# One encoder layer in 32-slot steps: another slot table, products in pairs, full-height second key passes, a later weight preparation, and the rounded inner values copied by ScalarE

## The chip, the cores and the metric

The kernel runs on one core of a Trainium2 chip. The metric is the time of one execution on the device in microseconds (us); lower is better. The engines are named as in the profile: PE (TensorE; PEld is its weight load), DVE (VectorE), ACT (ScalarE), POOL (GpSimd) and SP (SyncE, which only issues DMAs here; SPq is its queue).

## The reference

Sixteen batches of 512 tokens with 256 features go through one layer, all in float32:

```python
x = x + attention(layernorm(x))          # 8 heads, low-rank queries and keys (32 columns), softmax over 512 keys
x = x + ffn(layernorm(x))                # relu(y @ Wq1.T + b1) @ Wq2.T + b2, 1024 inner values
# Wq = clip(round(W / (mean|W| + eps)), -1, 1)
```

Query and key weights can be multiplied together beforehand, so a score is a product over 32 latent columns, plus rotary and bias parts. The kernel keeps float32 accuracy by splitting a value into a rounded part (fp32r, which the PE reads fast) and a lower part, the difference.

## The kernel before

The work is a software pipeline of **steps**, one for each batch, numbered s from -2 to 17; steps 2 to 13 are a hardware loop, unrolled by two. Step s does five things side by side: the first layer norm, projections and keys of batch s + 2 (the "A tasks"), the key maxima of batch s + 1 (the second half; its last LEAD score blocks belong to batch s + 2), the softmax and value products of batch s, the output projection O, second layer norm T and the first half of the inner layer (H0 to H3) of batch s - 1, and H4 to H7 and the output rows Y0 to Y3 of batch s - 2 (the "F tasks").

Each step has 32 **slots**, and every engine walks them in order; nothing reorders them. Each engine waits on semaphores at the places where it needs another's result. In a slot the PE does, in this order: one score block (bST, line 898), the slot's A task if there is one, one block for the maxima (bMX, line 910), the slot's F task, and then row sums (`sums`, L872 and L874) or value products (`product`, L883) if their slot has come. The block of slot n for the maxima is number n + LEAD of the batch, so the first block of the next batch comes in slot 32 - LEAD. It waits there for `ks_in[0]`, which counts the 13 DMAs that bring the keys of heads 0 to 3.

These keys are made by task G0: PE (two passes, L945 and L946, into bGA), ACT rounds (`gst`, L600), DVE makes the lower part (`gst`, L766). Then SP issues 12 DMAs `KS<-gst` (L371), an output row, `gscr<-grow` (L410, the result of task GB, to HBM), another output row, the load of the residual x (L421), and `KS<-gscr` (L375), which waits for `gscr<-grow` to have landed. G1 and SP's lines 393, 375 and 371 do the same for heads 4 to 7.

Tables place all this: TASKS_A and TASKS_F give the PE's and ACT's slots, V_AT the DVE's (slot, and 0 or 1 for before or after its reduction L694), S_AT the slots of the layer norms on ACT, G_AT those of POOL. ST and MX are two PSUM banks each, used in turn; the F tasks share one bank, bGF. Block n of the scores waits for exponential n - 2.

A task H is four PE passes into bGF (L980 and L981), the relu on ACT (`hid`, L612), a rounding cast on DVE (`hh`, L781) and, on POOL, the lower part (`hl`, L449; in the last steps DVE, L784). Y reads all eight hh and hl.

Of the kernel before, what the change touches and what calls it, by code (L numbers as in the profile page):

```python
# [5 lines left out]
F32 = mybir.dt.float32  # L6
# [5 lines left out]
P = 128  # L12
# [6 lines left out]
TASKS_A = {1: "G1", 3: "V", 9: "X0", 11: "X1", 13: "K", 16: "G0", 18: "GB", 30: "R"}  # L19
TASKS_F = {0: "H4", 2: "H5", 4: "H6", 6: "H7", 8: "O0", 10: "O1", 12: "Y0", 14: "Y1", 16: "Y2", 18: "Y3",  # L20
           20: "T0", 22: "T1", 24: "H0", 26: "H1", 28: "H2", 30: "H3"}
LEAD = 4


V_AT = {"LT1": (1, 0), "rec1": (1, 1), "H4": (2, 0), "back1": (2, 0), "un1": (2, 1), "G1": (3, 0),
# [5 lines left out]

S_AT = {"ln a": 7, "ln b": 8, "ln2 a": 17, "ln2 b": 18}
G_AT = {"pow": 6, "pow2": 14, "b2": 19, "battn": 29, "H4": 3, "H5": 5, "H6": 7, "H7": 9, "H0": 27, "H1": 29, "H2": 31,
# [28 lines left out]
def layer_kernel(nc, x, W_DQ, b_DQ, W_UQ, b_UQ, W_DKV, b_DKV, W_UK, b_UK, W_UV, b_UV, W_QR, b_QR, W_KR, b_KR,  # L62
# [22 lines left out]
    with ctx:  # L85
# [14 lines left out]
        ones32 = sb("ones32", [P, 32])  # L100
        neghalf = sb("neghalf", [P, NT])
# [48 lines left out]
        w1n = Ef[:, 0:2048].rearrange("p (n d) -> p n d", n=NF)  # L150
        w2n = Ef[:, 2048:4096].rearrange("p (n f) -> p n f", n=KD)
        wo = Ef[:, 4096:6144].rearrange("p (h n) -> p h n", h=H)
        wuq = Ef[0:DC, 6144:7168]
        wuk = Ef[0:DC, 7168:8192]
        Sf = esum[:, :, :].rearrange("p h s -> p (h s)")
        wuv = Sf[0:DC, 0:1024]
        LQ = Sf[:, 1024:1288].rearrange("p (h c) -> p h c", h=H)
        RK = Sf[:, 1288:1544].rearrange("p (h c) -> p h c", h=H)
        uvT = Sf[:, 1544:1800].rearrange("p (h c) -> p h c", h=H)
        X0f = x2[0][:, :, :].rearrange("p t d -> p (t d)")  # L160
        AF = X0f[:, 0:GCOLS]
        buv = X0f[:, 264:520].rearrange("p (h c) -> p h c", h=H)
        bsum = X0f[:, 520:776]
        bkT = X0f[:, 776:784]
        bqk = X0f[:, 784:792]
        ones128 = X0f[:, 792:920]
        gsum = X0f[:, 920:922]
        gcol = X0f[:, 922:924]
        grec = X0f[:, 924:926]
        negmagic = X0f[:, 926:927]  # L170
        X1f = x2[1][:, :, :].rearrange("p t d -> p (t d)")
        wqr = X1f[0:DC, 0:256]
        bot = X1f[:, 256:512]
        brow = X1f[0:H, 512:896].rearrange("h (k p) -> h k p", k=3)
        b1row = X1f[0:H, 896:1024]
        wabs = hid[:, :, :].rearrange("p f s -> p (f s)")
        onehot = un[0:H, :, :].rearrange("k g s -> k (g s)").rearrange("k (h p) -> k h p", h=H)

# [7 lines left out]
        TURN = (U, GF, ST[1], ST[0])  # L186
# [5 lines left out]
        w_f1 = sem("w_f1")  # L192
        w_f2 = sem("w_f2")
# [64 lines left out]
        N_QK, N_QR, N_K, N_F2, N_O = 4, 2, 8, 3, 4  # L258
# [72 lines left out]
        def _(sp):  # L331
# [19 lines left out]
            at = loads(w_f1)  # L351
            at(w1n, W1.rearrange("(n p) d -> p n d", p=P))
# [12 lines left out]
            at(bot, b_O.rearrange("(a n) -> a n", a=1).broadcast_to([P, D]))  # L365

# [16 lines left out]
            def step(st):  # L383
# [29 lines left out]
                if st.sm:  # L413
                    if not st.full and s == 0:
                        sp.wait_ge(su_act, 12)
                        sp.wait_ge(su_dve, 7)
                        sp.wait_ge(su_pe, 12)
                        sp.wait_ge(aw_done, 1)
# [12 lines left out]
        def _(pool):  # L431
# [5 lines left out]
            g.memset(ones128, 1.0).then_inc(cst, 1)  # L437
            g.memset(neghalf[:, :], -0.5).then_inc(o_sent[1], 16)
            g.memset(ones32[:, :], 1.0).then_inc(o_sent[0], 16)
            g.memset(negmagic, -MAGIC).then_inc(cst, 1)  # L440
            for i in range(2):
                g.memset(shift[i][:, :, 0:3 * DC].bitcast(F32), 0.0)
                g.memset(shift[i][:, :, 3 * DC:KM].bitcast(F32), 1.0).then_inc(cst, 1)
            pool.wait_ge(cst, 6)
# [575 lines left out]
```

## Time and profile before

| | us |
|---|---|
| median of three runs (range) | 1064.28 (1063.12 to 1064.98) |
| the profiled execution | 1064.33 |
| its span in the trace | 1062.1 |

| engine | busy, share of the span | of the steady step (60.33 us) |
|---|---|---|
| PE | 943.7 us, 89% | 56.06 us |
| DVE | 714.9 us, 67% | 43.68 us |
| ACT | 545.7 us, 51% | 32.78 us |
| POOL | 587.2 us, 55% | 37.48 us |

The trace is of the profiled execution, whose own time is 2.2 us more than its span, and which stands 0.05 us above the median of the runs. A row of the timeline gives start, duration, engine, line, operation and operands, and in brackets the idle time before it and what ended it. PE durations overlap, so the distance from one start to the next tells what an instruction costs.

### The profile page before, as it was taken

Reading aid. Unit: us, or ns where it says so; the run is one execution under the profiler, and the core shown is the slowest. Engines: PE = TensorE matmul, PEld = TensorE weight load, DVE = VectorE, ACT = ScalarE, POOL = GpSimd, SP = SyncE. Lnnn points to the kernel's source line nnn. Section 1 sums busy time; section 2 is a strip of 40 time slices with the busy share of each in tenths; the row PEclk is TensorE's granted clock in tenths of the full one; section 3 lists DMA queues with packets and bytes.
Section 4 is the critical chain, followed back from the end, with each engine's and each line's share of the span. In section 5 each row is a group of like instructions: output and inputs, shape, how many; then the busy total and the mean of one; then the engine's idle time right before and its main releaser. Section 6 shows DMA issues by size and latency. Waiting matters only on the chain.

```text
span 1062.1 us, 17255 instructions
## 1 busy us (share of the span) xinstructions
PE 943.7 (89%) x5034; PEld 566.4 (53%) x5034; DVE 714.9 (67%) x1361; ACT 545.7 (51%) x966; POOL 587.2 (55%) x450
## 2 busy tenths in 40 slices
PE   4487899899999989899998989999998989999897
PEld 2154344565656555465555555565655646564566
DVE  2366658767677676867677676767777676764364
ACT  2234446555555555646465555555465555646432
POOL 1003535737486674737576573747576473759550
PEclk9988989999999999999999999999999999999998
DMA  7212212112021213112131312202121311110100
GB/s 180 74 43 63 72 38 72 39 44 77 25 78 48 81 38 86 44 34 76 28 82 43 86 38 66 64 25 77 37 82 38 91 38 46 56 47 2 40 14 27
DMA packets 51927, 59.39 MB, mean 56 GB/s; under 512 B 9920, under 2 KB 37376, under 8 KB 51808
## 3 DMA queue, kind: packets, MB, share of 16 engines
q1 hardware_dynamic: 51872, 58.80, 20.4%
q14 instruction: 39, 0.32, 0.1%
q8 instruction: 16, 0.26, 0.1%
HBM read 21.28 MB, written 8.91 MB: 28 GB/s over the span
## 4 chain that ended last, share of the span: by engine, by line
PE 66%; DVE 16%; issue 6%; ACT 5%; SPq 2%; DMA 2%; POOL 1%; DVEq 0%; ACTq 0%; POOLq 0%
PE bMX L910 9%; PE bST L898 9%; PE bU L883 9%; PE bGF L989 5%; PE bGF L990 5%; PE bGF L980 4%; DVE shift L694 4%; PE bGF L981 3%; PE bL L872 3%; PE bGA L939 3%; PE bL L874 3%; PE bGF L968 3%; DVE hh L781 2%; SPq L371 2%; ACT xln L547 2%
## 5 line engine op out<-in xcount | busy, mean ns | idle before, releaser
L694 DVE TENSOR_REDUCE shift<-bMX 128x1 fp32r<-128x512 f32 x512 | 346.9, 687 | 179.1 <-PE bMX L910 176.0
L542 ACT ACTIVATE E<-bST 128x512 f32<-128x512 f32 x512 | 295.5, 595 | 282.5 <-PE bST L898 271.2
L910 PE MATMUL bMX<-KS,CQX 98*128 98x512 f32 x512 | 232.0, 457 | 35.9 <-DVE shift L694 21.2
L469 POOL TENSOR_TENSOR esum<-E 128x512 f32<-128x512 f32 x128 | 162.9, 1285 | 129.3 <-ACT E L542 127.6
L898 PE MATMUL bST<-CQS,KS 106*128 106x512 f32 x512 | 229.3, 450 | 0.0
L898 PEld LDWEIGHTS bST<-CQS,KS 106*128 106x128 f32 x512 | 97.5, 191 | 147.8 <-issue 70.5
L469 POOL TENSOR_TENSOR esum<-esum,E 128x512 f32<-128x512 f32 x128 | 163.5, 1289 | 22.5 <-ACT E L542 22.5
L449 POOL TENSOR_TENSOR hl<-hid,hh 128x512 fp32r<-128x512 f32 x116 | 152.9, 1328 | 22.3 <-DVE hh L781 22.3
L910 PEld LDWEIGHTS bMX<-KS,CQX 98*128 98x128 f32 x512 | 100.1, 197 | 85.8 <-DVE shift L694 50.6
L472 POOL TENSOR_TENSOR x<-x,b2row 128x1024 f32<-128x1024 f32 x16 | 38.3, 2395 | 191.4 <-ACT yln L555 191.4
L883 PE MATMUL bU<-E,V 128*32 128x512 f32 x1024 | 139.8, 618 | 0.0
L989 PE MATMUL bGF<-w2T,hh 128*128 128x256 f32 x464 | 116.4, 288 | 6.5 <-POOL hl L449 3.3
L612 ACT ACTIVATE hid<-bGF,b1col 128x512 f32<-128x512 f32 x119 | 81.9, 689 | 72.9 <-PE bGF L981 72.8
L990 PE MATMUL bGF<-w2T,hl 128*128 128x256 f32 x464 | 115.9, 287 | 0.0
L781 DVE CAST hh<-hid 128x512 fp32r<-128x512 f32 x128 | 99.5, 777 | 15.0 <-ACT hid L612 15.0
L980 PE MATMUL bGF<-yh,w1T 128*128 128x512 f32 x238 | 98.2, 413 | 12.0 <-DVE yl L778 10.4
L989 PEld LDWEIGHTS bGF<-w2T,hh 128*128 128x128 f32 x464 | 90.4, 195 | 9.3 <-issue 7.7
L981 PE MATMUL bGF<-yl,w1T 128*128 128x512 f32 x238 | 93.9, 395 | 0.0
L990 PEld LDWEIGHTS bGF<-w2T,hl 128*128 128x128 f32 x464 | 90.6, 195 | 2.3
L738 DVE STREAM_TRANSPOSE un<-bL 128x512 f32<-128x512 f32 x32 | 23.0, 718 | 60.6 <-PE bL L874 60.6
L980 PEld LDWEIGHTS bGF<-yh,w1T 128*128 128x128 f32 x238 | 44.9, 189 | 34.8 <-DVE yl L778 14.4
L968 PE MATMUL bGF<-M,un 128*128 128x256 f32 x248 | 59.6, 383 | 1.9 <-DVE un L748 1.6
(157 smaller groups left out, 1076.3 us busy)
## 6 DMA issues: line engine op xcount, KB each, us to landing
KS<-gst SPq DMA_DIRECT2D x384, 64.0 KB
xln<-in_L_attn_h_t SPq DMA_DIRECT2D x16, 512.0 KB, 4.2
x<-in_L_attn_h_t SPq DMA_DIRECT2D x16, 512.0 KB, 3.7
out<-ob SPq DMA_DIRECT2D x64, 128.0 KB, 1.7
CQS<-CQX SPq DMA_DIRECT2D x16, 192.0 KB, 2.5
E<-in_L_ffn_W SPq DMA_DIRECT2D x2, 1024.0 KB, 6.0
E<-in_L_attn_W_O SPq DMA_DIRECT2D x1, 1024.0 KB
gscr<-grow SPq DMA_DIRECT2D x16, 32.0 KB
```

The lines of the kernel that those rows point to most:

```text
L449: g.tensor_tensor(hl[:, f, :], hid[:, f % 4, :], hh[:, f, :], ALU.subtract).then_inc(hl_done, 1)
L469: g.tensor_tensor(esum[:, j, :], first, E[:, kt, j, :], ALU.add).then_inc(es_done, 1)
L542: a.activation(E[:, kt, j, :], ST[n % 2][:, :], ACT.Exp, scale=SCALE).then_inc(e_done, 1)
L694: v.reduce_max(shift[p][:, t, KM + head:KM + head + 1], MX[m % 2][:, :], AX.X).then_inc(mx_done, 1)
L781: v.tensor_copy(hh[:, i, :], hid[:, i % 4, :]).then_inc(hh_done, 1)
L883: last = mm(U[j * DC:(j + 1) * DC, :], V[p][:, kt, :], E[:, kt, j, :], start=(kt == 0), stop=(kt == NT - 1))
L898: mm(ST[n % 2][:, :], KS[st.par][:, gr * G + j, kt * P:(kt + 1) * P], CQS[st.par][:, :], start=True, stop=True).then_inc(st_full, 1)
L910: mm(MX[m % 2][:, :], CQX[p][:, t * P:(t + 1) * P], KS[p][0:KM, head, :], start=True, stop=True).then_inc(mx_full, 1)
L980: mm(bk[:, :], w1T[:, k, f], yh[:, k, :], start=(k == 0), stop=False)
L981: last = mm(bk[:, :], w1T[:, k, f], yl[:, k, :], start=False, stop=(k == KD - 1))
L989: mm(bk[:, 0:D], hh[:, f, q], w2T[:, f, :], start=(f == 0), stop=False)
L990: last = mm(bk[:, 0:D], hl[:, f, q], w2T[:, f, :], start=False, stop=(f == NF - 1))
```

## The change

- **Slots.** All tables are new and LEAD goes from 4 to 6. G0 moves from slot 16 to 18, GB from 18 to 20; with LEAD 6 the first block of the next batch stands in slot 26, not 28. H0 to H3 stand in slots 26, 28, 29 and 30 (before 24, 26, 28, 30), H4 to H7 in 2, 4, 6, 8 (before 0, 2, 4, 6).
- **Products in pairs.** Eight products in slots 1, 5, 9, ... become four pairs: in slots 8 and 24, and behind the sums in slots 0 and 16.
- **Key passes.** The second pass of a G task reads all 128 rows of A2 and T2, not 64; POOL zeroes the upper 64 rows of A2 once.
- **The rounded part.** `hh` is copied by ACT directly behind the relu, from `hid` in SBUF. DVE's cast is gone.
- **Preparation.** W1 and W2 are loaded in step -1 and not at the start; their scaling, clipping and transposes run in step 0, not in step -1; the output weights come earlier in step -1. Scratch tiles lie elsewhere. The add of battn moves from slot 29 to slot 1 of the next step on POOL.

```diff
-LEAD = 4
+LEAD = 6
-V_AT = {"LT1": (1, 0), "rec1": (1, 1), "H4": (2, 0), "back1": (2, 0), "un1": (2, 1), "G1": (3, 0),
-        "ln stats a": (3, 1), "H5": (4, 0), "ln stats b": (4, 1), "H6": (6, 0), "ln nmr": (7, 0), "H7": (8, 0),
+V_AT = {"LT1": (0, 1), "rec1": (0, 1), "back1": (1, 0), "un1": (1, 1), "G1": (2, 0), "H4": (3, 0),
+        "ln stats a": (4, 1), "H5": (5, 0), "ln stats b": (5, 1), "H6": (7, 0), "ln nmr": (7, 1), "H7": (9, 0),
...
+                if not st.full and s == -1:
+                    at = loads(w_f)
+                    at(w1n.rearrange("p (n d) -> p n d", n=NF), W1.rearrange("(n p) d -> p n d", p=P))
+                    for i in range(KD):
+                        at(w2n[i], W2[i * P:(i + 1) * P, :])
...
                     a.activation(hid[:, i % 4, :], bk[:, :], ACT.Relu, bias=b1col[:, i:i + 1]).then_inc(h_free, 1)
+                    act.wait_ge(h_free, b * NF + i + 1)
+                    a.activation(hh[:, i, :], hid[:, i % 4, :], ACT.Copy).then_inc(hh_done, 1)
...
                 elif kind == "H":
-                    dve.wait_ge(h_free, b * NF + i + 1)
-                    v.tensor_copy(hh[:, i, :], hid[:, i % 4, :]).then_inc(hh_done, 1)
...
                     if n == 0 and st.out:
                         sums(s - 1, 1)
+                        product(s - 1, 1 - st.par, 1, 2)
+                        product(s - 1, 1 - st.par, 1, 3)
                     if n == 16 and st.sm:
                         sums(s, 0)
-                    if n == 1 and st.out:
-                        product(s - 1, 1 - st.par, 1, NT - 1)
-                    if n >= 5 and n % 4 == 1 and st.sm:
-                        product(s, st.par, (n - 5) // 16, (n - 5) // 4 % NT)
+                        product(s, st.par, 0, 2)
+                        product(s, st.par, 0, 3)
+                    if n in (8, 24) and st.sm:
+                        product(s, st.par, n // 16, 0)
+                        product(s, st.par, n // 16, 1)
...
-                    last = mm(GA[:, :], A2[W:2 * W, c:c + P], T2[W:2 * W, :], start=False, stop=True)
+                    last = mm(GA[:, :], A2[:, c:c + P], T2[:, :], start=False, stop=True)
```

The PE in the loop, from task G0 to the first block of the next batch, before (bGA is the bank of the A tasks; the row with ks_in0 is the wait for the keys, the L980 rows ahead of it are H0 and H1):

```order
L945 MATMUL bGA<-T,A 128x512 [waits ga_free]
L946 MATMUL bGA<-T,A 128x512
...
L872 MATMUL bL<-esum,ones 32x512 [waits lt_done,e_done]
...
L974 MATMUL bGF<-ident,yln 128x128 [waits t_free]
...
L980 MATMUL bGF<-yh,w1T 128x512 [waits t_free]
...
L980 MATMUL bGF<-yh,w1T 128x512 [waits h_free]
...
L898 MATMUL bST<-CQS,KS 128x512 [waits e_done]
L908 ISA
L256 REGISTER_ALU [waits ks_in0]
L910 MATMUL bMX<-KS,CQX 128x512 [waits mx_done]
```

And after:

```order
L972 MATMUL bGA<-T,A 128x512 [waits ga_free]
L973 MATMUL bGA<-T,A 128x512
...
L1001 MATMUL bGF<-ident,yln 128x128 [waits t_free]
...
L920 MATMUL bST<-CQS,KS 128x512 [waits e_done]
L930 ISA
L260 REGISTER_ALU [waits ks_in0]
L932 MATMUL bMX<-KS,CQX 128x512 [waits mx_done]
L1007 MATMUL bGF<-yh,w1T 128x512 [waits t_free]
```

The sums of slot 16 now stand ahead of G0, and H0 and H1 stand behind the wait for the keys, no longer ahead of it.

ACT in the loop at one of the H tasks, after (before, one relu L612 stood between exponentials and nothing followed it):

```order
L547 ACTIVATE E<-bST 128x512 [waits st_full]
L616 REGISTER_ALU
L619 ACTIVATE hid<-bGF,b1col 128x512 [waits hl_done,gf_full]
L620 REGISTER_ALU
L621 ACTIVATE hh<-hid 128x512 [waits h_free]
L546 REGISTER_ALU
L547 ACTIVATE E<-bST 128x512 [waits st_full]
```

The copy stands between the relu and the next exponential. The DVE at the very start (step -2), before:

```order
L668 BN_STATS stats<-xln 128x6 [waits x_in]
L668 BN_STATS stats<-xln 128x6 x3
...
L678 TENSOR_SCALAR vareps<-mv 128x4 [waits mv_done0]
L625 CAST identr<-ident 128x128 [waits cst]
...
L643 TENSOR_TENSOR A<-x_0,A 64x264 [waits a1_done]
L682 SCALAR_TENSOR_TENSOR nmr<-mv,rstd 128x4 [waits rs_done0]
```

And after:

```order
L685 BN_STATS stats<-xln 128x6 [waits x_in]
L685 BN_STATS stats<-xln 128x6
L634 CAST identr<-ident 128x128 [waits cst]
...
L652 TENSOR_TENSOR A<-E,A 64x264 [waits a1_done]
L685 BN_STATS stats<-xln 128x6 x2
...
L695 TENSOR_SCALAR vareps<-mv 128x4 [waits mv_done0]
L699 SCALAR_TENSOR_TENSOR nmr<-mv,rstd 128x4 [waits rs_done0]
```

Two of the four statistics of the first layer norm now stand behind the query weights.

## Rows read from the trace of the kernel before

**Rows 1.** The page, costliest groups (count, busy us, mean ns, idle before).

```profile
L781 DVE CAST hh<-hid 128x512 fp32r<-128x512 f32 x128 | 99.5, 777 | 15.0 <-ACT hid L612 15.0
```

**Rows 2.** Timeline of the PE, one steady step from its sums on.

```profile
371.74 1.06 PE L872 MATMUL bL<-esum,ones 128*32 128x512 f32 x8
...
410.63 0.50 PE L898 MATMUL bST<-CQS,KS 106*128 106x512 f32 x1
...
425.22 0.39 PE L910 MATMUL bMX<-KS,CQX 98*128 98x512 f32 x1
...
432.07 1.06 PE L872 MATMUL bL<-esum,ones 128*32 128x512 f32 x8
```

**Rows 3.** Timeline of SP in the same step.

```profile
410.48 7.50 SPq L371 DMA_DIRECT2D KS<-gst  x12
...
418.80 0.31 SPq L410 DMA_DIRECT2D gscr<-grow  x1
...
420.67 0.27 SPq L375 DMA_DIRECT2D KS<-gscr  x1
```

**Rows 4.** The chain that ended last, in step 2.

```profile
240.23 3.90 DMA KS<-gscr
...
244.25 0.50 PE bMX L910
```

**Rows 5.** Timeline of the PE in step 0, at its slot 28.

```profile
127.29 0.50 PE L898 MATMUL bST<-CQS,KS 106*128 106x512 f32 x1
131.32 0.80 PE L910 MATMUL bMX<-KS,CQX 98*128 98x512 f32 x1 [3.53 <-DMA KS<-gscr]
```

**Rows 6.** Busy time by stretch (us from the span's start, engines, granted PE clock, DMA).

```profile
131.40:136.40 5.00, 5.00 (x17) 2.46 (x18) 1.39 (x2) 1.35 (x3) 2.14 (x1) 0.50 0.01 4
...
371.74:432.07 60.33, 56.06 (x308) 33.84 (x307) 43.68 (x84) 32.78 (x58) 37.48 (x29) 1.00 0.21 57
```

**Rows 7.** Timeline of the PE: blocks around a lone product (left out), H1, next slot.

```profile
421.69 0.39 PE L910 MATMUL bMX<-KS,CQX 98*128 98x512 f32 x1
...
423.34 0.40 PE L910 MATMUL bMX<-KS,CQX 98*128 98x512 f32 x1
423.58 0.40 PE L980 MATMUL bGF<-yh,w1T 128*128 128x512 f32 x1
...
424.52 0.40 PE L898 MATMUL bST<-CQS,KS 106*128 106x512 f32 x1
```

**Rows 8.** Timeline of the PE: a G task, the block behind it, sums.

```profile
404.00 0.40 PE L945 MATMUL bGA<-T,A 128*128 128x512 f32 x1
...
405.10 0.28 PE L989 MATMUL bGF<-w2T,hh 128*128 128x256 f32 x1
...
407.11 1.06 PE L872 MATMUL bL<-esum,ones 128*32 128x512 f32 x8
407.99 1.04 PE L874 MATMUL bL<-E,ones 128*32 128x512 f32 x8
```

**Rows 9.** Timeline of ACT: a layer norm from SBUF, relu of H1, two exponentials.

```profile
410.00 1.08 ACT L555 ACTIVATE yln<-x,nmr,rstd 128x256 f32<-128x256 f32 x2
...
424.80 0.69 ACT L612 ACTIVATE hid<-bGF,b1col 128x512 f32<-128x512 f32 x1 [0.66 <-PE bGF L981]
425.39 1.08 ACT L542 ACTIVATE E<-bST 128x512 f32<-128x512 f32 x2
```

**Rows 10.** Timeline of the DVE: two casts, gst.

```profile
375.99 0.36 DVE L781 CAST hh<-hid 128x512 fp32r<-128x512 f32 x1
...
381.14 1.29 DVE L781 CAST hh<-hid 128x512 fp32r<-128x512 f32 x1
...
409.74 0.71 DVE L766 SCALAR_TENSOR_TENSOR gst<-bGA,bG,gst 128x512 fp32r<-128x512 f32 x1
```

**Rows 11.** Timeline of POOL: two adds of the row sums.

```profile
390.10 2.52 POOL L469 TENSOR_TENSOR esum<-esum,E 128x512 f32<-128x512 f32 x2
```

**Rows 12.** Timeline of the DVE at the start: first layer norm, then the query weights, then nmr.

```profile
4.27 1.40 DVE L668 BATCH_NORM_STATS2 stats<-xln 128x6 f32<-128x256 f32 x4 [2.32 <-DMA xln<-in_L_attn_h_t]
...
12.16 0.16 DVE L682 SCALAR_TENSOR_TENSOR nmr<-mv,rstd 128x4 f32<-128x4 f32 x1
```

More of the change, by code:

```diff
@@ L159, in layer_kernel @@
[L159 to L171, printed above, removed]
@@ L413, in step @@
                 if st.sm:
[L414 to L418, printed above, removed]
+                    if not st.full and s == 1:
+                        sp.wait_ge(turn_done, 8)
                     if st.ffn:
@@ L453, in step @@
                 for n in range(SLOTS):
+                    if st.out and n == G_AT["battn"]:
+                        pool.wait_ge(xr_in, s * 16)
+                        g.tensor_tensor(x2[1 - st.par][:, :, :], x2[1 - st.par][:, :, :],
+                                        battn[:, None, :].broadcast_to([P, NT, D]), ALU.add).then_inc(xb_done, 1)
                     if st.a and n == G_AT["pow"]:
@@ new lines, in output_weights @@
+            def output_weights(n):
+                if n == 6:
+                    act.wait_ge(uv_turned, 1)
+                    a.activation(uvT, tv, ACT.Copy)
+                    a.activation(buv, tbv[:, :, None].broadcast_to([P, H, DC]), ACT.Copy).then_inc(uv_done, 1)
+                if n == 10:
+                    act.wait_ge(m_full, 1)
+                    a.activation(M[:, :, :].rearrange("p g d -> p (g d)"), ST[0][:, :], ACT.Copy)
+                    a.activation(bsum, ST[1][:, 0:D], ACT.Copy, scale=1.0 / DC).then_inc(m_done, 1)
@@ L567, in step @@
                     if not st.full and s == -1:
-                        other_weights(n)
+                        output_weights(n)
+                    if not st.full and s == 0:
+                        inner_weights(n)
             def act_a_task(st, task, n):
@@ L699, in step @@
                     if not st.full and s == -1:
-                        other_weights(n)
+                        output_weights(n)
+                    if not st.full and s == 0:
+                        inner_weights(n)
             def dve_task(st, task):
@@ L859, in other_weights, with inner_weights @@
-                if n == 20:
-                    mm(L[:, 0:D], ones128, bsum, start=True, stop=True).then_inc(su_pe, 1)
+                    last.then_inc(m_full, 1)
+                if n == 12:
+                    pe.wait_ge(m_done, 1)
+                    mm(L[:, 0:D], ones128[:, :], bsum, start=True, stop=True).then_inc(ba_full, 1)
                 if n == 31:
-                    pe.wait_ge(su_act, 12)
-                    pe.wait_ge(su_dve, 7)
+                    pe.wait_ge(ba_done, 1)
                     pe.wait_ge(mask_in, 16 * 2 * NT)
+            def inner_weights(n):
+                if n == 5:
+                    pe.wait_ge(abs_done, 3)
+                    pe.wait_ge(b1_done, 1)
+                    mm(GF[:, 0:2], ones128[:, :], gsum, start=True, stop=False)
+                    mm(GF[:, 1:2], ones128[:, :], wsum[:, 7:8], start=False, stop=True).then_inc(gsum_full, 1)
+                i = n // 2 - 7
+                if n % 2 == 0 and 0 <= i < 8:
+                    pe.wait_ge(clip_done, 2 if i < 4 else 6)
+                    wait(pe, turn_done, i)
+                    for j in range(4):
+                        if i < 4:
+                            n1 = (i % 2) * 4 + j
+                            src = w1n[:, n1 * D + (i // 2) * P:n1 * D + (i // 2 + 1) * P]
+                        else:
+                            n2 = 2 * (i - 4) + j // 2
+                            src = w2n[j % 2][:, n2 * P:(n2 + 1) * P]
+                        last = tr(GF[:, j * P:(j + 1) * P], src, ident[:, :])
+                    last.then_inc(turn_full, 1)
+                if n == 31:
+                    pe.wait_ge(turn_done, 8)
```

213 lines of the change are left out of this document (103 added, 110 removed), and 8 rows, old and new, of the table V_AT.

## The prediction

> **What bounds the kernel now.** I read the page for the shares, then one step of the loop on each engine, because the steps repeat: sums to sums takes 432.07 - 371.74 = 60.33 us [rows 2], and twelve such steps are 724 of the span's 1062 us. The PE is busy for 56.06 of these 60.33 us, the DVE for 43.68, ACT for 32.78 and POOL for 37.48 [rows 6]. So at first sight the PE bounds the loop and everything that shortens its row is a gain. The reader is to look next for a chain that the PE meets at one point only: the keys. DVE finishes `gst` at 409.74 + 0.71 = 410.45 [rows 10], SP starts its twelve issues at 410.48 and issues `KS<-gscr` at 420.67 [rows 3]. How long that one takes is seen where the PE waited for it, in step 2: 3.90 us, and the block for the maxima starts 0.12 us after it [rows 4]. In the steady step the same gives 420.67 + 3.90 = 424.57, and the block that needs the keys starts at 425.22 [rows 2]. **The keys come only 0.65 us ahead of their use.** From the end of `gst` to the keys it is 424.57 - 410.45 = 14.1 us, and little of it depends on the PE. In step 0, where the PE has less to do, it waits 3.53 us there [rows 5].
>
> **What the PE no longer does.** A slot's two blocks plus an H cost 424.52 - 423.34 = 1.18 us, an H alone 424.52 - 423.58 = 0.94, so a pass 0.235 and a pair of blocks 0.47. With one product between them, the two blocks' distance is 423.34 - 421.69 = 1.65, so a lone product costs 1.18 [rows 7]; a group directly behind another costs 407.99 - 407.11 = 0.88 [rows 8]. Joining two stretches therefore saves 0.30. Before there are ten stretches in a step (eight products and two sums), after it four: 6 x 0.30 = 1.8 us. A G task with the block behind it takes 405.10 - 404.00 = 1.10 us instead of 3 x 0.235 = 0.705 [rows 8]; with 128 rows I take the even distance, a saving of 0.39 for each of three, 1.2 us. Bounds: nothing, where the half height is not the cause, to 1.2. Together 3.0 us a step, 36 in the loop, if the PE's row were all.
>
> **What the slot table does to the keys.** G0 stands in slot 18 and its consumer in slot 26: eight slots in place of twelve. By the prices above, with 1.9 for a Y (407.11 - 405.10, less the 0.1 that the sums' change of shape takes [rows 8]) and some 0.36 for the four small transposes of a T, the PE's own work from the start of slot 18 to that block is eight pairs and one block (4.0), G0 and GB (0.94), Y2 and Y3 (3.8), T0 and T1 (0.7), a pair of products (1.18 + 0.88), 11.5 us. The chain over the same stretch: the exponential starts some 0.54 after the slot and takes 0.5, the two layer norms of slot 18 stand ahead of gst on ACT (1.08 for two [rows 9]), then gst 0.69 and DVE's part 0.71 [rows 10] with 0.1 between: 3.5 us; then the 14.1. That is 17.6, so **the PE waits about 6.1 us in slot 26** in every step with keys. SP does the same as before in the same order, so I see nothing that shortens the 14.1. Bounds for the 14.1: 12.5 (the last landing nearer to the 1.9 us that the write `gscr<-grow` takes, 418.80 to 420.67, were the load of x not ahead of it) to 15.
>
> **From slot 26 to the next sums.** The PE's own work there is 7.2 us (six further blocks of the maxima and six of the scores, four H, the R task), but now four H stand in slots 26, 28, 29, 30. H1 starts at 423.58 [rows 7] and its relu at 424.80, so 1.22 us later, and relu takes 0.69 [rows 9]; the next H may then start. That alone is 1.98 us for each H that follows directly. The copy comes on top on ACT. No row shows it. Its nearest rows are the exponentials behind the relu (two in 1.08, so 0.5 apart), and the layer norm from SBUF (1.08 for two of 256 columns) [rows 9]; I take 0.5 plus a wait of 0.06 on the relu, with bounds of 0.4 and 0.9. Walking slot by slot from the block in slot 26 (0): relu of H0 at 1.5, copy 2.2, exponentials 27 and 28 to 3.7, R to 4.2, relu of H1 to 4.9, copy, exponential 29; H2 on the PE from 4.95, its relu to 6.9; H3 from 6.9, its relu to 8.85, copy to 9.4, the last exponential to 10.0. The sums need it: they start at **10.1**, not 7.2.
>
> **From the sums to slot 18.** The PE's own work: sums with two products twice (2 x 3.8), 17 pairs (8.0), G1 and V (0.9), four H (3.8), a pair of products (2.1), O0 and O1 (3.1), X (0.7), Y0 and Y1 (3.8), K (1.3): 31.3 us, where the trace has 410.63 - 371.74 = 38.9 with one H less and one Y more [rows 2]. Of the waits there some go: the cast takes 0.36 us on the DVE when POOL is idle and 1.29 when it is not [rows 10], 777 ns on average and 99.5 us in all [rows 1], and that held up the maxima and the layer norm. New is that POOL has between exponential 4 and Y0 eleven operations at 1.26 [rows 11] and one power of some 1.0, 14.9 us, all behind battn; Y0 then waits about 1.3, and ACT's alternation with H5 to H7 and the keys of heads 4 to 7 cost another 1.1. So 33.7 (bounds 32.3 and 35).
>
> **Sum for a step.** 33.7 + 17.6 + 10.1 = 61.4 us. The PE's wait has a second price. In step 0 the granted clock after the 3.53 us of waiting is 0.50, so 1.2 GHz, for all of 131.4 to 136.4 [rows 6], and the first block takes 0.80 us instead of 0.39 [rows 2, 5]. Before, no steady step has that; its clock is 1.00. With about 4 us at the low level behind the new wait, H0 and H1 come later and the sums move by 1.4 us (bounds 0 and 3). That makes **62.8 us for 60.33**, 2.45 more, 29 us in twelve steps.
>
> One rule of the Trainium skill speaks against the copy: "Perfetto Trace Analysis", Optimizing Scalar/DVE Operations, says that where the DVE has a faster mode it beats ScalarE, and that DVE and GpSimd share a read port. By the first half the move is a loss: the copy stands ahead of the last exponential and so 0.56 us on the path, 7 us in the loop. By the second half it is a relief for DVE and POOL. The trace bears out both (0.36 and 1.29); the sum above holds the loss and a part of the gain.
>
> **The ends.** At the start two of the four statistics wait behind the query weights. Before, nmr comes at 12.16, held by these weights only [rows 12]; after, half of the 1.40 us of statistics, the aggregates and the power on POOL follow: +3.2 us. In step -1 the clips and transposes are gone, about -5; in step 0 they come back beside softmax, with the wait for the keys, about +5. Step 1 has the chain like a steady step without Y: +5. Steps 14 and 15 have no keys to wait for, save on products and lose by the alternation with ACT: +2. At the end an H costs relu and copy in a row, 1.3, instead of 1.06 on the DVE, for eight H: +2. In all +12 (bounds 2 and 18). **Total: the profiled execution's 1064.33 + 29 + 12 = 1105 us.** Its time is the median's (1064.28), so nothing is to be converted.
>
> **Rivals.** (1) The keys bind, but the clock's fall hides in the wait: 61.4 us a step, +13, ends +10: 1087. For it: most of a fall could pass while the PE waits. Against: in step 0 it did not. Chance 0.2. (2) The clock stays low through the whole stretch to the sums: 13.0 in place of 10.1, 64.3 a step: +48 and +15, 1127. Chance 0.1. The Trainium skill, "TensorE: Matmul & The Clock Gate", Part 1, has the low clock as the PE's default, released by activity. (3) **Faster**: the keys are there in slot 26. It needs the 17.6 us to shrink below 11.5, or the PE to be late by 6 for another reason. Then the step is 50.0 of own work + 2.9 for the sums' wait + 2.4 before slot 18 + 1.3 for T1's lower part ahead of H0 = 56.6 us, -45 in the loop, with the ends even about 1020. For it: SP's issues may run faster where less else moves. Against: twelve issues took 7.5 us here whether or not other transfers ran. It decides when the chain from slot 18 is under about 16.3 us. Chance 0.12. (4) The two effects cancel within 2 us: 0.03. My forecast has 0.55.
>
> **How the numbers follow.** About 0.2%, 2 us, is what a measurement of this kernel can tell from no change. Slower by more: 0.55 + 0.2 + 0.1 = 0.85; same 0.03; faster 0.12. The range reaches from a chain of 13.0 and a cheap copy (about 60.3 a step, ends +4: 1068) to rival 2 with the upper bounds (1130). It leaves out rival 3 and a part of the margins.
>
> **What would show each step.** In the profile after: the block of slot 26 with an idle of 5 to 6 us put down to `KS<-gscr`, in every step with keys; SP's twelve issues unchanged at 7.5 us; `gst` of G0 ahead of that block by 14 us; the granted clock under 1.00 in every steady step; products and sums in four stretches with starts 0.88 apart inside; G passes 0.235 apart; a copy of 0.6 us on ACT; the sums waiting for ACT by over 1 us. A wait in slot 26 of less than 2 us would prove the forecast wrong, and a step below 60 us would too.

## The result, and the profile after

The changed kernel takes 1124.34 us (median of 4 runs, 1119.20 to 1127.32) against 1063.92 (4 runs, 1063.12 to 1064.98) on the same chip: a ratio of 1.056, 95% interval 1.052 to 1.061. It is slower by 60 us. The profiled execution took 1127.32 us, its span is 1125.5 us, 63.4 more than before.

First, what the PE waited for over the whole span (us in total, times, longest).

```profile
PE bMX L932 <- DMA KS<-gscr: 84.8, 16, 10.2
...
PE bGF L1007 <- ACT hid L619: 15.1, 32, 1.3
PE bL L894 <- ACT E L547: 12.4, 12, 1.1
```

The keys are now waited for in every batch. One steady step, on the PE's timeline, from its sums (L894) over slot 18 (876.40) and the block of maxima in slot 26 (L932) to the next sums; it answers to [rows 2]:

```profile
841.90 1.06 PE L894 MATMUL bL<-esum,ones 128*32 128x512 f32 x8 [1.08 <-ACT E L547]
842.78 1.05 PE L896 MATMUL bL<-E,ones 128*32 128x512 f32 x8
843.63 1.91 PE L905 MATMUL bU<-E,V 128*32 128x512 f32 x16
845.47 0.50 PE L920 MATMUL bST<-CQS,KS 106*128 106x512 f32 x1
845.80 0.39 PE L972 MATMUL bGA<-T,A 128*128 128x512 f32 x1
846.03 0.39 PE L973 MATMUL bGA<-T,A 128*128 128x512 f32 x1
...
876.40 0.40 PE L920 MATMUL bST<-CQS,KS 106*128 106x512 f32 x1
...
893.20 0.79 PE L932 MATMUL bMX<-KS,CQX 98*128 98x512 f32 x1 [4.92 <-DMA KS<-gscr]
...
904.69 0.64 PE L894 MATMUL bL<-esum,ones 128*32 128x512 f32 x4 [0.99 <-ACT E L547]
```

The PE does what the prediction credited it with: sums and two products stand 0.88, 0.85 and 1.84 us apart, and the passes of a G task 0.23. But in slot 26 it stands still for 4.92 us, the next pass takes 0.79 instead of 0.40, and the sums wait 1.0 us for the last exponential. What the PE waits for is seen on SP's timeline of the same step, the counterpart of [rows 3]:

```profile
879.80 7.51 SPq L371 DMA_DIRECT2D KS<-gst  x12
...
888.16 0.31 SPq L415 DMA_DIRECT2D gscr<-grow  x1
888.71 0.34 SPq L380 DMA_DIRECT2D out<-ob  x1
889.24 0.41 SPq L423 DMA_DIRECT2D x<-in_L_attn_h_t  x1
889.99 0.26 SPq L375 DMA_DIRECT2D KS<-gscr  x1
```

and in the chain of waits, where the last landing has its own row:

```profile
888.16 1.81 DMA gscr<-grow
889.99 3.08 DMA KS<-gscr
```

From the end of `gst` (879.78) to the block it is 13.4 us; before, 425.22 - 410.45 = 14.8, of which 0.65 was slack. The chain has hardly changed. Its consumer stands two slots earlier, and its start two slots later. The granted clock by stretch (columns as in [rows 6]):

```profile
829.70:833.70 4.00, 4.00 (x11) 3.20 (x12) 1.33 (x2) 1.38 (x3) 0.00 (x0) 0.50 0.26 88
833.70:841.90 8.20, 6.33 (x25) 4.28 (x24) 3.41 (x6) 6.91 (x12) 5.62 (x5) 0.92 0.00 1
841.90:876.40 34.50, 32.75 (x196) 20.68 (x197) 24.97 (x53) 19.69 (x36) 20.05 (x16) 1.00 0.13 33
876.40:893.20 16.80, 11.88 (x80) 8.92 (x78) 9.31 (x16) 8.98 (x17) 11.02 (x8) 0.99 0.43 115
893.20:904.69 11.49, 9.38 (x34) 6.69 (x34) 4.74 (x7) 8.35 (x15) 5.52 (x5) 0.86 0.09 30
```

A step is 34.5 + 16.8 + 11.5 = 62.8 us here and 63.4 on the mean of twelve ((968.21 - 207.43) / 12, from sums to sums), since steps with less and with more time at the low clock take turns (granted clock 0.97 over this step, 0.95 over the one before, which takes 63.36 us) and the first two of the twelve take 63.8 and 64.9. Over the loop that is 36.4 us more than before (a mean step of 60.37 there); the other 27 of the 63.4 lie at the two ends. The copy, on the page:

```profile
L621 ACT ACTIVATE hh<-hid 128x512 fp32r<-128x512 f32 x128 | 80.8, 631 | 4.1
```

It answers to [rows 1]: 631 ns on ScalarE for 777 on VectorE.

### The profile page after: what moved, and what is told of

The parts are those of the page before. It is cut to its first block, busy times and chain, and to the rows that moved or that the text cites. A ratio compares the mean times of both kernels' runs of the same rounds, so it can differ in the third digit from the quotient of the medians.

```text
span 1125.5 us, 17278 instructions
## 1 busy us (share of the span) xinstructions
PE 932.7 (83%) x5036; PEld 610.7 (54%) x5036; DVE 640.2 (57%) x1235; ACT 604.4 (54%) x1096; POOL 575.5 (51%) x451
## 4 chain that ended last, share of the span: by engine, by line
PE 54%; SPq 12%; DVE 9%; ACT 8%; DMA 8%; issue 7%; POOL 1%; ACTq 0%; DVEq 0%; POOLq 0%
SPq L371 11%; PE bU L905 8%; PE bMX L932 7%; PE bST L920 6%; PE bGF L1007 5%; PE bGF L995 5%; DMA KS<-gscr 4%; PE bGF L1008 4%; ACT hid L619 4%; DVE shift L711 3%; PE bGF L1016 3%; PE bL L894 3%; PE bGF L1017 3%; PE bGA L966 3%; DMA gscr<-grow 3%
## 5 line engine op out<-in xcount | busy, mean ns | idle before, releaser
L711 DVE TENSOR_REDUCE shift<-bMX 128x1 fp32r<-128x512 f32 x512 | 342.1, 685 | 279.5 <-PE bMX L932 278.7
L932 PE MATMUL bMX<-KS,CQX 98*128 98x512 f32 x512 | 239.8, 474 | 120.3 <-DMA KS<-gscr 84.8
L932 PEld LDWEIGHTS bMX<-KS,CQX 98*128 98x128 f32 x512 | 106.0, 208 | 169.4 <-issue 69.2
L452 POOL TENSOR_TENSOR hl<-hid,hh 128x512 fp32r<-128x512 f32 x116 | 148.4, 1282 | 25.6 <-ACT hh L621 25.5
L920 PEld LDWEIGHTS bST<-CQS,KS 106*128 106x128 f32 x512 | 102.9, 202 | 80.0 <-issue 55.8
L905 PE MATMUL bU<-E,V 128*32 128x512 f32 x1024 | 127.0, 614 | 0.0
L1007 PE MATMUL bGF<-yh,w1T 128*128 128x512 f32 x238 | 106.5, 447 | 19.5 <-ACT hid L619 15.1
L1008 PE MATMUL bGF<-yl,w1T 128*128 128x512 f32 x238 | 101.5, 426 | 0.0
L621 ACT ACTIVATE hh<-hid 128x512 fp32r<-128x512 f32 x128 | 80.8, 631 | 4.1
L1007 PEld LDWEIGHTS bGF<-yh,w1T 128*128 128x128 f32 x238 | 50.3, 211 | 43.3 <-ACT hid L619 29.7
L905 PEld LDWEIGHTS bU<-E,V 128*32 128x32 f32 x1024 | 31.2, 112 | 71.9 <-issue 65.1
```

Source lines behind the costliest of these rows:

```text
L452: g.tensor_tensor(hl[:, f, :], hid[:, f % 4, :], hh[:, f, :], ALU.subtract).then_inc(hl_done, 1)
L711: v.reduce_max(shift[p][:, t, KM + head:KM + head + 1], MX[m % 2][:, :], AX.X).then_inc(mx_done, 1)
L905: last = mm(U[j * DC:(j + 1) * DC, :], V[p][:, kt, :], E[:, kt, j, :], start=(kt == 0), stop=(kt == NT - 1))
L920: mm(ST[n % 2][:, :], KS[st.par][:, gr * G + j, kt * P:(kt + 1) * P], CQS[st.par][:, :], start=True, stop=True).then_inc(st_full, 1)
L932: mm(MX[m % 2][:, :], CQX[p][:, t * P:(t + 1) * P], KS[p][0:KM, head, :], start=True, stop=True).then_inc(mx_full, 1)
L1007: mm(bk[:, :], w1T[:, k, f], yh[:, k, :], start=(k == 0), stop=False)
```

## The experiments

Twelve kernels. Names with "a_" and the two called `best` are edits of the changed kernel, those with "b_" edits of the kernel before. Unless said otherwise, steps are means of the twelve steady ones in the profiled execution. The kernel before stands at 1065.69, 1064.09 and 1062.99 us in the three groups of runs (four kernels each), which is 60.4 us a step.

### The lookahead alone

```diff
-LEAD = 6
+LEAD = 4
```

> The changed kernel with one number put back: the maxima run four slots ahead of the scores, not six, so the first block that needs the keys of the next batch stands in slot 28. Theory (the keys bind: the chain from gst to KS<-gscr of 13.4 us sets when that block can start): slots 26 and 27 (H0 of 0.94 us, three passes, and what ACT adds) now lie ahead of the wait, so it falls from 5.0 us to about 2.7, the stretch at the low clock is shorter, and a step goes from 63.4 to about 61 us: 1090 to 1100 us in all, against 1124. Rival (the four H alternating with ACT ahead of the sums are what counts, the wait only hides in them): the wait falls but the sums come no earlier, within 0.5 us a step, 1118 to 1130.

Measured: 1061.06 us, ratio 0.9966 (0.9947 to 0.9985). Steps of 58.6 to 59.3 us, every third one of 60.0; 59.1 on the mean. One number takes back all of the loss. The wait for the keys falls by more than expected, to 0.5 to 1.2 us:

```profile
721.62 0.49 PE L932 MATMUL bMX<-KS,CQX 98*128 98x512 f32 x1 [0.62 <-DMA KS<-gscr]
...
780.37 0.49 PE L932 MATMUL bMX<-KS,CQX 98*128 98x512 f32 x1 [0.75 <-DMA KS<-gscr]
```

The keys come no earlier in their step: 721.62 - 670.33 = 51.29 us from the sums to the block, and 893.20 - 841.90 = 51.30 in the changed kernel. What has shrunk is the stretch from the block to the next sums, 7.5 us (8.6 with the low clock) instead of 11.5 to 12.2, with H0 and three passes now ahead of the block. Over the whole span the keys' waits fall from 84.8 to 26.0 us, and none of the PE's other waits falls by more than 4 us. Even so, in every third step the low clock follows it (busy times: the stretch at the block in slot 28 of such a step, then a step without and the step with it):

```profile
780.20:784.20 4.00, 3.83 (x10) 2.61 (x11) 1.38 (x2) 2.41 (x5) 2.65 (x3) 0.62 0.31 103
...
670.33:729.07 58.74, 52.97 (x307) 35.08 (x307) 39.00 (x75) 37.06 (x68) 36.68 (x29) 1.00 0.22 58
729.07:788.99 59.92, 54.37 (x306) 36.01 (x307) 38.91 (x75) 36.80 (x67) 36.81 (x29) 0.97 0.21 57
```

The two steps issue the same work; the second is 1.2 us longer, with 1.4 us more of busy time for the PE. (The expectation of `a_lead4_rows` below says "in turn"; it is every third.)

### The clock's price alone

```diff
+                        if st.sm and m == SLOTS:
+                            pe.wait_ge(ga_free, a_index(st, "GB") + 1)
+                            for _ in range(17):
+                                mm(GA[:, :], A1[:, 0:P], T2[:, :], start=True, stop=True)
                         if t == 0 and head % G == 0:
                             pe.wait_ge(ks_in[head // G], (b + 1) * N_KS * 16)
```

> The changed kernel with 17 further passes of 512 columns into a free bank, whose result nobody reads, in slot 26 ahead of the wait for the keys (17 x 0.235 = 4.0 us at the full clock), in each step that has softmax. The keys do not come earlier, so the time measures the price of the lower clock alone. Theory: the wait of 5.0 us becomes one of 1.0 us, the clock behind it stays at 1.00, and what the prediction put down to it (1.4 us a step between slot 26 and the sums, and some more behind them) comes back: a step of 61.5 to 62.3 us and 1100 to 1112 in all. Rival (the fall of the clock hides in the alternation of H with ACT): a step of 63.4 as before, 1122 to 1127.

Measured: 1107.19 us (1104.69 to 1109.58), 17 less than the changed kernel's 1124.34, a step of 62.0. 14 x 4.0 = 56 us of work more for the PE make the kernel faster, since they keep it at 2.4 GHz. The block comes no earlier in its step (51.5 us from the sums, before the fill 51.3), its pass takes 0.49 us instead of 0.79, and the H passes behind it are 0.24 apart instead of 0.43:

```profile
879.15 0.49 PE L936 MATMUL bMX<-KS,CQX 98*128 98x512 f32 x1 [1.21 <-DMA KS<-gscr]
879.48 0.40 PE L1011 MATMUL bGF<-yh,w1T 128*128 128x512 f32 x1
879.72 0.40 PE L1012 MATMUL bGF<-yl,w1T 128*128 128x512 f32 x1
...
827.65:889.58 61.93, 56.50 (x324) 38.17 (x324) 39.08 (x75) 37.04 (x68) 36.67 (x29) 1.00 0.20 55
```

The clock is worth 63.4 - 62.0 = 1.4 us a step, and 10.4 us from block to sums (889.58 - 879.15) instead of 11.5 or 12.2. That speaks against rival 1 (the fall hides) and rival 2 (3 us a step).

### The landing of the key rows

```diff
+                if st.a:
+                    sp.wait_ge(g_sent, (s + 3) * 16)
+                    key_rows(st.par, 0)
                 if st.ffn:
                     send(st, 3)
                 if st.sm:
...
-                if st.a:
-                    sp.wait_ge(g_sent, (s + 3) * 16)
-                    key_rows(st.par, 0)
```

> The changed kernel with SyncE's order changed: KS<-gscr is issued as soon as the write of gscr has landed, ahead of the last quarter of the result and of the load of x. Theory (SP's row is on the path): the two issues ahead of it, 0.55 + 0.75 us, go, and a landing that no longer shares the queues with the load of x comes after about 2.5 to 3.2 us instead of 3.2, so the keys come 1.3 to 1.9 us earlier and a step is that much shorter: 61.5 to 62.1 us, 1100 to 1108 in all. Rival (gscr's own write has only just landed when the issue is reached, so the wait for it takes the place of the two issues): less than 0.7 us a step, 1115 or more.

Measured: 1100.85 us (1100.01 to 1103.05), a step of 61.5. The size is that of the theory, the reason is not. SP's timeline and the block on the PE:

```profile
865.76 0.32 SPq L415 DMA_DIRECT2D gscr<-grow  x1
867.57 0.26 SPq L375 DMA_DIRECT2D KS<-gscr  x1
```

```profile
869.50 0.49 PE L932 MATMUL bMX<-KS,CQX 98*128 98x512 f32 x1 [3.62 <-DMA KS<-gscr]
```

`KS<-gscr` is issued 1.81 us behind the write of gscr, and in the changed kernel it was 889.99 - 888.16 = 1.83. The two issues ahead of it had stood inside the write's landing and cost nothing. What was saved is the landing itself: at most 869.50 - 867.57 = 1.9 us with nothing ahead of it, 3.1 with the result and the load of x ahead. What else moved in these stretches is seen in the row of each landing (columns as in [rows 6], the DMA engines' busy share is the last number but one), in the changed kernel and here:

```profile
889.99:893.08 3.09, 0.00 (x0) 0.00 (x0) 0.00 (x0) 0.00 (x0) 2.12 (x2) 0.99 0.78 221
```

```profile
867.57:869.50 1.93, 0.00 (x0) 0.01 (x1) 0.00 (x0) 0.00 (x0) 1.93 (x2) 1.00 0.23 76
```

The keys' 16 KB share busy DMA engines in the one case, 0.78, and not in the other, 0.23. Which of the two larger transfers counts was not tried apart. That is 1.2 us a step off the wait (3.6 to 3.95, once 4.6, instead of 4.8 to 5.2, once 6.0); the other 0.6 of the step's 1.9 lies behind it, with less time at the low clock.

### Both, and the copy priced

The kernels `a_lead4_rows` (the first and third edit together), `a_lead4_rows_cast` (the cast back on VectorE besides) and `a_cast_dve` (the cast alone, on the changed kernel). The cast's edit:

```diff
-                    act.wait_ge(h_free, b * NF + i + 1)
-                    a.activation(hh[:, i, :], hid[:, i % 4, :], ACT.Copy).then_inc(hh_done, 1)
...
                 elif kind == "H":
+                    dve.wait_ge(h_free, b * NF + i + 1)
+                    v.tensor_copy(hh[:, i, :], hid[:, i % 4, :]).then_inc(hh_done, 1)
```

> The changed kernel with two earlier edits together: maxima four slots ahead (first block that needs the keys in slot 28) and KS<-gscr issued ahead of the last quarter of the result and the load of x. With four slots alone the wait for the keys was 0.52 to 1.17 us in each steady step and the steps took 58.6 and 60.3 us in turn, every second one with the lower clock behind that short wait. Theory (keys and clock were the whole rest): the keys come 1.3 us earlier, no wait is left, the clock stays at 1.00 and a step takes 57.5 to 58.3 us: 1038 to 1050 in all. Rival (the H tasks alternating with ACT ahead of the sums bind by then): the wait goes, a step still takes 59 us, 1055 to 1062.

Measured: 1042.02 us (1039.29 to 1042.54), ratio 0.9785 (0.9764 to 0.9805). As the theory has it: no wait for the keys in eleven of the twelve steady steps, 57.9 us a step.

> The kernel of the run above with the inner values' rounded part cast by VectorE again instead of copied by ScalarE, so that the copy is priced where no wait for the keys hides it. The prediction's term: the copy stands 0.56 us on the path to the sums, so without it a step is 0.4 to 0.6 us shorter and the time 5 to 8 us below that of the run above. Rival (casts of up to 1.3 us beside GpSimd hold up the maxima and the layer norm, as the kernel before shows): 0.5 us a step longer, 5 to 8 us above. Within 2 us: the two cancel.

Measured: 1037.09 us (1035.92 to 1040.14), ratio 0.9743 (0.9723 to 0.9762), 4.9 us below the run above and the fastest of all. But the copy's price is not where the prediction had it. Busy times of one step with the copy, of two with the cast:

```profile
713.30:771.16 57.86, 52.73 (x306) 35.02 (x307) 38.86 (x75) 36.80 (x67) 36.80 (x29) 1.00 0.21 59
```

```profile
656.99:715.92 58.93, 54.30 (x306) 35.51 (x307) 42.31 (x84) 32.28 (x60) 37.29 (x28) 0.97 0.21 58
715.92:773.66 57.74, 53.02 (x306) 34.95 (x307) 42.29 (x84) 32.05 (x59) 37.27 (x28) 1.00 0.22 59
```

At the full clock a step with the cast is 0.1 to 0.2 us shorter, not 0.56; and four of the twelve with the cast meet a lower clock and take 59 to 60 us, so that the loop's mean is even longer (58.2). The gain lies behind the loop: 153.4 us with the copy, 147.9 with the cast. (The two profiled executions are 2.0 us apart, the medians 4.9: the one with the cast is the longest of its five.)

> The changed kernel with the rounded part of the inner values cast by VectorE from SBUF again, right ahead of nothing else, in the places that the table of VectorE has for the H tasks. Theory of the prediction (the copy stands on ACT ahead of the last exponential, 0.56 us on the path to the sums, and gives back less on VectorE): 0.3 to 0.6 us a step faster, 1115 to 1121. Rival (the shared port counts for more: eight casts at up to 1.3 us and eight lower parts slow down together and the lower parts hold up the next H): slower than the changed kernel by 0.5 to 1 us a step, 1130 to 1138. If within 2 us of 1124, ACT has the time to spare.

Measured: 1129.77 us, but from 1116.93 to 1133.61 in four runs, and a profiled step of 63.4. In the profiled execution, the shortest of the four, the sums' wait for ACT falls from 1.0 to 0.4 us and the step stays where it was; what follows the steady steps takes 1114.8 - 966.4 = 148.4 us instead of 157.3, as in the pair of kernels above. The three others took 1127 to 1134 us and have no trace, so the median is not explained. With the keys late, the copy's price in a step cannot be read here.

> The changed kernel with maxima four slots ahead, KS<-gscr issued first, and the rounded part copied by ScalarE only in steps that have softmax; in the last two steps VectorE casts it as before. In the two runs with four slots and the key rows first, the steady steps took 57.9 us with the copy and 57.7 with the cast (but some of the latter 59 to 60, with a lower clock), and what follows the last steady step took 153.4 and 147.9 us. Theory: the copy costs next to nothing beside softmax and 5.5 us in the two steps without it, where relu and copy stand in a row and nothing else needs ScalarE. So this kernel takes 57.9 a step and the short tail: 1034 to 1039. Rival (the tail's 5.5 us come from the last steps with softmax, 14 and 15): 1040 to 1043.

```diff
-                    act.wait_ge(h_free, b * NF + i + 1)
-                    a.activation(hh[:, i, :], hid[:, i % 4, :], ACT.Copy).then_inc(hh_done, 1)
+                    if st.sm:
+                        act.wait_ge(h_free, b * NF + i + 1)
+                        a.activation(hh[:, i, :], hid[:, i % 4, :], ACT.Copy).then_inc(hh_done, 1)
```

(and VectorE's cast under `if not st.sm`). Measured: 1040.53 us (1039.13 to 1041.62). The rival's range holds it: what follows the steady steps takes 151.3 us, 2.1 less than with the copy throughout, and 3.4 more than with the cast throughout.

### The parts one by one, on the kernel before

> The kernel before with 128-row key passes alone. Theory (1.2 us a step saved on TensorE, of which the keys, 0.65 us ahead of their use, let about 0.65 through for G0 and GB and 0.4 for G1): about 0.6 to 1.0 us a step faster, 1051 to 1058. Rival (every gain on TensorE that makes it meet another engine brings a wait and a lower clock, as pairs and passes together did): slower than before by 20 us or more, 1085 to 1122.

```diff
-                    last = mm(GA[:, :], A2[W:2 * W, c:c + P], T2[W:2 * W, :], start=False, stop=True)
+                    last = mm(GA[:, :], A2[:, c:c + P], T2[:, :], start=False, stop=True)
```

(with the other rows of A2 set to zero at the start). Measured: 1048.61 us (1045.49 to 1051.45), ratio 0.9861 (0.9836 to 0.9886), a step of 59.18: 1.19 us less for three passes, the full sum of the prediction's term. No steady step waits for the keys there, though their use has moved nearer to their issue: 776.13 - 771.98 = 4.15 us, where it was 4.55 (425.22 - 420.67). The 0.4 us fit into the 0.65 that the prediction gave the keys.

> The kernel of the run above with key passes over 64 rows for the small part, as before the change. The prediction's term: a G task with the block behind it costs 1.10 us with a half height pass and 0.705 without, three times in a step, so 1.2 us a step slower: 1048 to 1056 with the step at 59.1. Rival (the pass's height has nothing to do with that price, or TensorE has the time in waits that are there anyway): within 3 us of the run above.

The same edit undone on `best`. Measured: 1057.23 us (1053.55 to 1058.94), a step of 59.02 instead of 57.87. Both ways the height of three passes is 1.15 to 1.19 us. The page of `best_half` and of `best`, the small part's pass:

```profile
L976 PE MATMUL bGA<-T,A 64*128 64x512 f32 x48 | 25.2, 525 | 0.0
```

```profile
L976 PE MATMUL bGA<-T,A 128*128 128x512 f32 x48 | 20.0, 416 | 0.0
```

> The kernel before with two parts of the change alone: products in pairs behind slots 0, 8, 16 and 24, and key passes over all 128 rows; slots, preparation, lookahead and the cast on VectorE as before. The prediction's term: TensorE saves 1.8 + 1.2 = 3.0 us a step. The keys, 0.65 us ahead of their use before, then come about 0.5 us late, since 0.8 us of passes and 0.3 us of products between slot 16 and slot 28 are gone. Theory (the parts are gains, and only the keys take some back): a step of 57.4 + 0.5 to 59 us, the longer where the short wait lowers the clock: 1030 to 1048 in all against 1064. Rival (the pairs make TensorE wait for ScalarE's exponentials, or half height passes were not the cause of their price): less than 1 us a step, 1052 to 1064.

Its edits are that of `b_rows128` and that of `b_pairs`, below. Measured: 1121.96 us (1118.03 to 1132.17), ratio 1.0572. The expectation, 1030 to 1048, misses by over 70 us.

> The kernel before with products in pairs alone. With pairs and 128-row passes together it took 1122 us: TensorE waited 2.05 us for gst of heads 4 to 7 ahead of the V task in each step and 0.7 to 1.6 us for maxima where VectorE and GpSimd were both busy without a break, and its clock fell behind these waits. Theory (pairs free 1.8 us and put them in one piece of TensorE's row, so that it meets VectorE's row too early in the slots of before): most of that loss comes back here, 1090 to 1125. Rival (the loss comes from the passes, not the products): 1045 to 1064.

```diff
                         sums(s - 1, 1)
-                    if n == 1 and st.out:
-                        product(s - 1, 1 - st.par, 1, NT - 1)
-                    if n >= 5 and n % 4 == 1 and st.sm:
-                        product(s, st.par, (n - 5) // 16, (n - 5) // 4 % NT)
+                        product(s - 1, 1 - st.par, 1, 2)
+                        product(s - 1, 1 - st.par, 1, 3)
...
+                    if n in (8, 24) and st.sm:
+                        product(s, st.par, n // 16, 0)
+                        product(s, st.par, n // 16, 1)
```

Measured: 1136.66 us (1135.55 to 1138.36), ratio 1.0697: the worst of all, 65.7 us a step, from an edit that saves work on the engine that is busiest. Where it goes is seen in the ten us ahead of the sums of slot 0, first the kernel before, then this one:

```profile
844.40:854.40 10.00, 10.00 (x50) 5.96 (x50) 7.15 (x11) 7.13 (x13) 9.15 (x7) 1.00 0.24 80
```

```profile
909.20:919.20 10.00, 7.51 (x32) 5.20 (x30) 10.00 (x11) 5.91 (x11) 10.00 (x7) 1.00 0.00 0
```

The PE is busy for 7.5 us instead of 10, VectorE and GpSimd for all of it. VectorE's timeline there, then GpSimd's:

```profile
909.29 1.49 DVE L781 CAST hh<-hid 128x512 fp32r<-128x512 f32 x1
...
911.90 1.54 DVE L781 CAST hh<-hid 128x512 fp32r<-128x512 f32 x1
...
914.56 2.64 DVE L781 CAST hh<-hid 128x512 fp32r<-128x512 f32 x1
```

```profile
909.20 3.95 POOL L469 TENSOR_TENSOR esum<-esum,E 128x512 f32<-128x512 f32 x3 [1.64 <-ACT E L542]
913.12 1.46 POOL L449 TENSOR_TENSOR hl<-hid,hh 128x512 fp32r<-128x512 f32 x1
914.54 2.37 POOL L476 TENSOR_TENSOR x<-x,battn 128x1024 f32<-128x1024 f32 x1
916.88 2.69 POOL L449 TENSOR_TENSOR hl<-hid,hh 128x512 fp32r<-128x512 f32 x2
```

A cast that takes 0.36 us alone takes 2.64 when it comes 0.02 us behind the start of a 2.37 us instruction of GpSimd; it ends 0.29 us after that one's end. The Trainium skill, "SBUF — State Buffer", Who interferes with whom, says that a VectorE instruction in a two-port mode, which a cast can enter, shares a port pair with GpSimd: whoever issues first holds it for the whole instruction and the other blocks. By that rule, the trace agrees, with 2.35 us to the end of GpSimd's instruction and 0.29 behind it. The page:

```profile
L781 DVE CAST hh<-hid 128x512 fp32r<-128x512 f32 x128 | 149.8, 1170 | 17.5 <-ACT hid L612 17.5
```

So 777 ns [rows 1] have become 1170, 3.1 us a step on VectorE, and the maxima behind the casts come late: the PE waits for them 83 times, 65.8 us in all (36 times and 21.2 us in the kernel before), and 32.3 us for `gst` ahead of the V task (16.0 before). The low clock stands behind these waits (0.95 over a step). That makes a chain that fits the rows, not one that is shown: that the alignment of casts with GpSimd is the cause and not something else of the pairs was not tried by itself. Pairs with the copy on ScalarE, in the slots of before, would have been the run.

> The kernel before with the rounded part of the inner values copied by ScalarE right behind the relu, as in the change, and nothing else. Here every second slot alone has an H. Theory A (the copy stands ahead of the next exponential, and ScalarE sets the pace in slots with an H): 0.2 to 0.6 us a step longer, 1067 to 1072. Theory B (VectorE and GpSimd share a way to SBUF and the cast that shrinks from up to 1.3 us to nothing frees the maxima and the layer norm): 0.3 to 0.8 us a step shorter, 1055 to 1060. The relief of VectorE is 8 x 0.78 us a step; whether it shows depends on how often TensorE waits for it.

The change's two lines in `act_f_task`, and VectorE's cast gone. Measured: 1100.55 us (1097.93 to 1101.24), ratio 1.0336, 63.0 us a step. Theory A in its direction, at 2.6 us a step far beyond its 0.2 to 0.6. The copies put off the exponentials, GpSimd's sums come later, and behind them the power that the layer norm of X0 needs: it starts 837.98 - 823.96 = 14.02 us behind the step's sums, and 13.47 in the kernel before. X0 and the clock behind it:

```profile
842.91 1.12 PE L934 MATMUL bGA<-ident,xln 128*128 128x128 f32 x4 [3.31 <-ACT xln L547]
```

```profile
839.00:844.00 5.00, 1.69 (x8) 1.22 (x6) 3.03 (x4) 3.03 (x6) 5.00 (x6) 0.87 0.16 39
844.00:849.00 5.00, 5.00 (x24) 2.60 (x23) 1.67 (x3) 1.25 (x3) 3.64 (x3) 0.79 0.00 0
```

In the kernel before, X0 waits 0.96 us and the maxima ahead of it 1.05 and 0.20. Measured from the sums of slot 0, X0 starts at 842.91 - 823.96 = 18.95 us here and at 812.47 - 794.07 = 18.40 there. So the chain is 0.55 us longer, which is the copy's price in the prediction; but the three short waits have become one of 3.31, and the clock falls behind it. The other 2 us of the step lie from there on, with the low clock in them; how much of them is the clock's was not tried apart.

## Why the prediction was right, and where it was not

Forecast were 1105 us (1068 to 1130) and slower with 0.85; 1124 is inside the range, 19 above the forecast. The mechanism in the loop is the one that was forecast. That the sum of a step meets the rows so well (62.8 us both) is in part luck: the stretch up to slot 18 is 0.8 us longer than forecast, the one from there to the block 0.8 shorter. By its own steps:

- **The wait for the keys in slot 26.** Right in place, cause and weight: `a_lead4` takes it nearly away and the loss with it. It is 4.8 to 5.2 us in most steps instead of 6.1, since the last landing takes 3.08 us and not 3.90, and the PE's own work ahead of it is 11.9 and not 11.5. (The terms of the forecast's 3.5 us up to the end of `gst` add up to 3.6; measured are 3.4.) The bound below (a landing near 1.9 us, were the load of x not ahead) is what `a_rows_first` shows.
- **The low clock behind it.** 1.4 us a step forecast; `a_fill` measured 1.4.
- **The alternation of H with ACT.** Forecast 10.1 us from the block to the sums at full clock, 10.4 in `a_fill`; an H that follows the one before directly starts 901.57 - 899.53 = 2.04 us behind it, where the prediction took 1.98 (its own terms, 1.22 and 0.69, give 1.91). The sums' wait for ACT is 1.0 us; over 1 was forecast.
- **Sums to slot 18.** 33.7 forecast, 34.5 measured (876.40 - 841.90).
- **What the PE saves.** 1.2 us for the passes: 1.15 and 1.19 in two surroundings. 1.8 for the products: the PE's busy time in a step falls from 54.87 (`b_rows128`) to 52.73 (`a_lead4_rows`), 2.1, which fits; but these two kernels differ in all their slots too, so the price of the pairs alone is not shown. And a saving on the PE's row is not one of time: in the slots of before the pairs cost 5.4 us a step. The prediction counted them as a gain without that condition, and no run shows pairs taken out of the new slots.
- **The copy.** 0.56 us a step on the path forecast, 0.1 to 0.2 measured at full clock; after the loop 5.5 measured: 2.1 in the last two steps, where 2 were forecast, and 3.4 in steps 14 and 15 (`best`), where +2 was to cover everything.
- **The ends: the term that was mis-sized.** 12 us forecast (bounds 2 to 18), 27 measured: up to the sums of step 2, 17 where 8 were forecast, and from the last steady sums on 10 where 4 were. At the start the forecast let step -1 win 5 us. It left out that step -1 has a wait for the keys as well: 5.61 us, which is followed by 21 us at the low clock, where the kernel before has 0.78 (columns as in [rows 6], the clock is the third number from the end; after, then before):

```profile
84.00:105.00 21.00, 19.68 (x55) 10.97 (x56) 15.46 (x30) 11.43 (x20) 7.51 (x6) 0.51 0.26 72
```

```profile
84.00:105.00 21.00, 15.91 (x57) 7.70 (x58) 14.46 (x29) 10.01 (x19) 8.54 (x7) 0.78 0.23 60
```

The sums of step 2 start at 207.43 us after, 190.31 before, and 191.99 in `a_lead4_rows`. So of 17 us lost by then, 15.4 belong to the keys and the clock. The 1.7 that are left are what the preparation's new place costs less what passes and products save in steps 0 and 1; the two were not taken apart. The last steps lose 9.9 us (157.3 from the last steady sums on, 147.4 before); `a_lead4_rows` has 153.4 there, and of its 6.1 above the kernel before the copy makes up 5.5.

Of the 60 us, then: 63 come back with one number (`a_lead4`), so the keys' wait, the clock behind it and what is stacked up behind the block are all of it and somewhat more; what is left of the change under the new slots is worth, with SP's order and the cast, 27 us against the kernel before (`a_lead4_rows_cast`), of which some 14 are the passes' (`b_rows128`). The preparation's new place was not tried apart.

## What to carry over

When a consumer is moved ahead in a slot table, look at the chain of DMAs behind it before counting the work saved; the price is the wait and then the lower clock behind it. Parts of a change don't add up where a schedule is fitted: pairs cost 74 us and the copy 36 in the old slots, and both together are in kernels that beat the one before by 5 to 22 us (`a_lead4`, `a_lead4_rows`, `best`) once slots and lookahead fit. Price a part in the schedule that it is meant for, and put little transfers that somebody waits for ahead of large ones that nobody does.

## What was not expected of the hardware

- The low clock follows short waits too, not in every step: 0.75 us of waiting for the keys in `a_lead4` was followed by a granted clock of 0.62, 0.62 us one step earlier by 1.00; and of the four steps of `a_lead4_rows_cast` with a clock of 0.97, three had no wait for the keys and one a wait of 0.65 us. The kernel before has waits of 0.96 and 1.05 us in its steady steps and a clock of 1.00.
- A 64-row pass between 128-row passes costs 0.39 us more than one of 128 rows with half of them zero. The Trainium skill, "TensorEngine Tiling (Array Packing)", Key Properties, says that a change of the tiling mode drains the engine. By that rule, the trace agrees: 525 against 416 ns for the pass, which is 0.11 of the 0.39; the rest is not in the pass's own duration.
- A landing of 1.9 us became 3.1 when 128 KB of result and 512 KB of x were issued up to 1.3 us ahead of it. The DMA engines were busy for only 0.2 of that step, but for 0.78 of the landing; in the 1.9 us it was 0.23. The mean share of a step says nothing of the moment when somebody waits.
